# Weight bounds moved from GpSimd to VectorE, a bias moved into TensorE, and a reordered expert stage in a graph and mixture-of-experts kernel

**Trace summary.** How to read it: one execution, slowest core, us unless ns; L and a number is a source line. 1 busy time by engine, 2 the same in 40 slices (tenths; PEclk the granted TensorE clock), 3 DMA queues, 4 the chain that set the end, 5 groups by cost and what they waited for, 6 DMA issues and landing times. The chain is left out here.

```text
span 3181.9 us, 55441 instructions
## 1 busy us (share of the span) xinstructions
PE 2998.3 (94%) x17989; PEld 1694.3 (53%) x17989; DVE 1990.0 (63%) x5193; ACT 927.7 (29%) x2064; POOL 268.5 (8%) x380
## 2 busy tenths in 40 slices
PE   6999996789999999999999999999999999988998
PEld 4777774344444444444444444444444444446776
DVE  8999997655555555555554555555466666667776
ACT  4898887011111111111111111111111111116554
POOL 0000000840000000000000000000000000004342
PEclk9999987899999999999999999999999999998999
DMA  4333324322222212222222222222222222211000
GB/s 129 92 92 92 92 82 125 112 85 71 71 71 71 71 61 70 71 71 71 71 71 71 71 71 71 69 68 67 69 82 82 82 82 82 82 37 44 21 24 26
DMA packets 136730, 233.87 MB, mean 74 GB/s; under 512 B 12805, under 2 KB 107140, under 8 KB 136610
## 3 DMA queue, kind: packets, MB, share of 16 engines
q1 hardware_dynamic: 131666, 217.53, 21.1%
q0 software_dynamic: 4944, 14.81, 1.7%
HBM read 186.58 MB, written 45.74 MB: 73 GB/s over the span
## 5 line engine op out<-in xcount | busy, mean ns | idle before, releaser
L1637 PE MATMUL bank<-tab,region 128*128 128x512 f16 x9604 | 2151.5, 381 | 13.9 <-DVE tab L949 13.6
L1637 PEld LDWEIGHTS bank<-tab,region 128*128 128x128 fp8e4 x9604 | 941.8, 98 | 1071.8 <-DVE tab L949 17.8
L1288 ACT ACTIVATE tab<-later 128x539 fp8e4<-128x539 uint8 x588 | 336.1, 675 | 1.9 <-DVE later L866 1.9
L1050 DVE SCALAR_TENSOR_TENSOR region<-bank,c_back,later 128x256 f32<-128x256 f32 x196 | 94.8, 484 | 360.5 <-PE bank L1595 360.5
L833 DVE TENSOR_SCALAR region<-iota_w,src_col,src_w 128x540 bf16<-128x540 int16 x858 | 310.8, 415 | 0.4 <-issue 0.3
L1391 ACT ACTIVATE sd<-mv,eps_c 128x1 f32<-128x1 f32 x196 | 57.8, 295 | 833.0 <-DVE mv L1057 833.0
L1045 DVE TENSOR_TENSOR region<-bank,region 128x256 f16<-128x256 f32 x196 | 83.3, 425 | 283.0 <-ACT region L1387 283.0
L1387 ACT ACTIVATE region<-bank 128x256 f16<-128x256 f32 x196 | 75.1, 383 | 584.8 <-PE bank L1585 584.8
L695 POOL DMA_DIRECT2D region<-in_x x49 | 26.4, 540 | 2116.5 <-DVE tab L1075 2115.1
L1720 PE MATMUL bank<-tab 128*128 128x384 f16 (+1 forms) x816 | 139.5, 326 | 30.4 <-DVE tab L1147 26.8
L1595 PE MATMUL bank<-later,region 128*128 128x256 f16 x1176 | 161.7, 274 | 0.9 <-DVE region L1045 0.9
(11 more groups left out here) (237 smaller groups left out, 2709.0 us busy)
## 6 DMA issues: line engine op xcount, KB each, us to landing
region<-adjacency SPq DMA_DIRECT2D x196, 784.0 KB, 4.3
adjacency<-tab SPq DMA_DIRECT2D x12, 3136.0 KB, 13.6
region<-in_x POOLq DMA_DIRECT2D x48, 128.0 KB, 2.3
out<-region SPq DMA_DIRECT2D x48, 128.0 KB, 1.7
tab<-in_x SPq DMA_DIRECT2D x1, 6016.0 KB
dstf<-in_L_ffn_W POOLq DMA_DIRECT2D x16, 256.0 KB, 3.7
srcf<-in_L_ffn_W POOLq DMA_DIRECT2D x16, 256.0 KB, 3.9
tab<-in_L_ffn_W SPq DMA_DIRECT2D x4, 512.0 KB, 5.2
```

Source lines behind the costliest of these rows:

```text
L1050: tile_own.done(v.scalar_tensor_tensor(out=Z, in0=bank[4][:, 0:D], scalar=c_back[:, ds(n, 1)], in1=bias[:], op0=ALU.mult, op1=ALU.add))
L1288: ins = a.activation(stage[h][:, :, slot, f * LANES:f * LANES + n], counts[:, :, 0:n], ACT.Copy, saturate=False)
L1637: ins = mm(acc[a][:, :], A_s[:, a, m, :], tab[:, here + m, :], start=m == 0, stop=m == T - 1)
```

**Old kernel.**

| | before |
|---|---|
| median of 3 runs | 3183.35 us (3171.54 to 3184.22) |
| profiled execution, its own time | 3183.52 us |
| profiled execution, span | 3181.9 us |
| TensorE busy | 2998.3 us (94%) |
| VectorE busy | 1990.0 us (63%) |
| ScalarE busy | 927.7 us (29%) |
| GpSimd busy | 268.5 us (8%) |

**Computes.**

```python
x = x + gnn(layernorm(x), src, dst, ...)                  # 4 layers
x = x + ffn(layernorm(x)[None], ...)[0]                   # 8 experts, top 2, B = 1

def gnn(x, rows, cols, W_in, b_in, Wl, bl, Wg, bg, gamma, beta):
    deg = segment_sum(1, rows) + 1.0; dinv = rsqrt(deg)
    h = x @ W_in + b_in
    for l in range(4):
        msg = segment_sum((h * dinv)[cols], rows) * dinv
        ctx = mean(h, axis=0) @ Wg[l] + bg[l]
        z = relu((h + msg) @ Wl[l] + bl[l] + ctx)
        h = (z - mean(z)) * rsqrt(var(z) + EPS) * gamma[l] + beta[l]
    return h

def ffn(x, Wr, br, W1, b1, W2, b2, gamma, beta):
    logits = mean(x, axis=1) @ Wr + br
    w = softmax(softmax(logits) * scale)                  # scale from a capacity
    top_w, top_i = top_k(w, 2); top_w = softmax(top_w)
    y = sum over the two experts e of top_w * (gelu(x @ W1[e] + b1[e]) @ W2[e] + b2[e])
    return layer_norm(y + x) * gamma + beta
```

**Patch.**

- The residual rows no longer get the second bias on GpSimd. TensorE adds it as one more matmul of 256 columns ahead of each `down` product, from three bf16 parts of the scaled bias (`b2_rows`, small VectorE operations once). GpSimd keeps the inverse roots and the addition of the last beta.
- The expert weights are no longer squared and summed on GpSimd. ScalarE issues their reads (2 x 16 pieces of 256 KB) in the first layer, and VectorE takes the largest absolute value of a piece with one reduction, in two of every three tiles of that layer. The bounds come from these maxima. For this the first layer is written apart from the loop over layers.
- The normalized rows `xf` are made by ScalarE instead of VectorE and kept four groups deep. In the expert stage the second and third transposes of the next group come ahead of the second `down`, and their splits after `up` 5 instead of at the end.
- At the start `x` comes in six pieces with a semaphore each, ahead of most of the other parameters, which come in one transfer each instead of four; `bl + bg` is added at the start of the layers. In the routing the transposes, the first expert's weights and the softmax of two values are ordered anew.

```diff
@@ -491,7 +498,8 @@
 
         def layers(eng, one):
 
-            with eng.Fori(0, LAYERS - 1) as l:
+            one(0, 0, False)
+            with eng.Fori(1, LAYERS - 1) as l:
                 one(l, l * T, False)
             one(LAYERS - 1, (LAYERS - 1) * T, True)
 
@@ -513,21 +521,20 @@
                              v[full:full + rest * P].rearrange("(r e) -> r e", e=P)).then_inc(edges_in, 16)
                 sp.dma_start(raw[rest:rest + 1, CH - 1, 0:NE - full - rest * P],
                              v[full + rest * P:NE].rearrange("(r e) -> r e", r=1)).then_inc(edges_in, 16)
+            sp.wait_ge(raw_set, 2)
+            sp.dma_start(X[:, 0, :], x[0:P, :]).then_inc(x0_in, 16)
             sp.dma_start(Win_s[:], W_in.rearrange("(k p) f -> p k f", p=P)).then_inc(wts_in, 16)
             sp.dma_start(bin_s[:], b_in.rearrange("(o f) -> o f", o=1).to_broadcast([P, D])).then_inc(wts_in, 16)
-            for s, v in ((gam, gamma), (bet, beta), (blg, bl), (bg_s, bg)):
-                for l in range(LAYERS):
-                    sp.dma_start(s[:, l, :], v[l:l + 1, :].to_broadcast([P, D])).then_inc(wts_in, 16)
+            for c in range(MLOOP):
+                t, n = 1 + c * XT, XT if c < MLOOP - 1 else XT - 1
+                sp.dma_start(X[:, t:t + n, :], x[t * P:(t + n) * P, :].rearrange("(t p) f -> p t f", p=P)).then_inc(x_in[c], 16)
+            sp.dma_start(X[0:LAST, T - 1, :], x[(T - 1) * P:N, :]).then_inc(x_in[MLOOP - 1], 16)
+            for s, v in ((gam, gamma), (bet, beta), (blg, bl)):
+                sp.dma_start(s[:], v.rearrange("(o l) f -> o l f", o=1).to_broadcast([P, LAYERS, D])).then_inc(wts_in, 16)
             sp.dma_start(Wr_s[:], Wr.rearrange("(k p) e -> p k e", p=P)).then_inc(wts_in, 16)
             sp.dma_start(br_s[:], br.rearrange("(o e) -> o e", o=1)).then_inc(wts_in, 16)
             sp.dma_start(fgam[:], fgamma.rearrange("(o f) -> o f", o=1).to_broadcast([P, D])).then_inc(wts_in, 16)
             sp.dma_start(fbet[:], fbeta.rearrange("(o f) -> o f", o=1).to_broadcast([P, D])).then_inc(wts_in, 16)
-
-
-            sp.wait_ge(raw_set, 2)
-            sp.dma_start(X[:, 0, :], x[0:P, :]).then_inc(x0_in, 16)
-            sp.dma_start(X[:, 1:T - 1, :], x[P:(T - 1) * P, :].rearrange("(t p) f -> p t f", p=P)).then_inc(x_in, 16)
-            sp.dma_start(X[0:LAST, T - 1, :], x[(T - 1) * P:N, :]).then_inc(x_in, 16)
 
 
             def write(h, m0, width):
@@ -542,7 +549,9 @@
             sp.wait_ge(a_written[1], 16 * (MLOOP + 1))
 
             def layer_weights():
+                sp.dma_start(bg_s, bg.rearrange("(o l) f -> o l f", o=1).to_broadcast([P, LAYERS, D])).then_inc(wl_in, 16)
                 sp.dma_start(Wl_s, Wl.rearrange("l (k p) f -> p l k f", p=P)).then_inc(wl_in, 16)
+                sp.dma_start(b1_all[:], b1.rearrange("e (p c) -> p e c", c=FC)).then_inc(b1_in, 16)
                 sp.dma_start(Wg_s, Wg.rearrange("l (k p) f -> p (l k) f", p=P)).then_inc(wl_in, 16)
 
             def fast():
@@ -640,54 +652,6 @@
 
 
             pool.wait_ge(tab_ready, T)
-
-            width = SCAN // EX
-            pieces = [w.rearrange("e (p c) f -> p e (c f)", p=P)[:, :, c * width:(c + 1) * width]
-                      for w in (W1, W2) for c in range(D * FF // P // width)]
-            each = len(pieces) // 2
-
-            def fetch(c):
-                if c > 1:
-                    pool.wait_ge(scan_done, c - 1)
-                if c < len(pieces):
-                    nc.gpsimd.dma_start(scan_s[c % 2].rearrange("p (e c) -> p e c", e=EX),
-                                        pieces[c]).then_inc(scan_in[c % 2], 16)
-                else:
-                    nc.gpsimd.dma_start(scan_s[c % 2][:, 0:EX * FC].rearrange("p (e c) -> p e c", c=FC),
-                                        b1.rearrange("e (p c) -> p e c", c=FC)).then_inc(scan_in[c % 2], 16)
-
-            def square(x):
-                own.done(nc.gpsimd.tensor_tensor(x, x, x, ALU.mult))
-                own.hold()
-
-            def total(sums, width, to):
-                while width > 1:
...
-            for m in sums:
-                own.done(nc.gpsimd.memset(m, 0.0))
-            own.wait()
-            fetch(0)
-            for c in range(len(pieces)):
-                fetch(c + 1)
-                m = sums[c // each]
-                hold(pool, scan_in[c % 2], (c // 2 + 1) * 16)
-                square(scan_s[c % 2])
-                if c:
-                    pool.wait_ge(scan_done, c)
-                nc.gpsimd.tensor_tensor(m, m, scan_s[c % 2].rearrange("p (e c) -> p e c", e=EX),
-                                        ALU.add).then_inc(scan_done, 1)
-            hold(pool, scan_done, len(pieces))
-            hold(pool, scan_in[0], (len(pieces) // 2 + 1) * 16)
-            for k, m in enumerate(sums):
-                total(m, width, e_lim[:, k * EX:(k + 1) * EX].unsqueeze(2))
...
@@ -703,23 +667,17 @@
                 hold(pool, pool_ffn, t + 1)
                 nc.gpsimd.tensor_tensor(rs[0:r, :], sd[0:r, :], half_c[0:r, :], ALU.pow).then_inc(frstd_ready, 1)
 
-            def residuals(t):
+
+            def add_beta(t):
                 r = rows(t)
-                if t >= 3 * SUP:
-                    pool.wait_ge(y_taken, t - 3 * SUP + 1)
                 hold(pool, xf_ready, t + 1)
-                nc.gpsimd.tensor_tensor(xfb[0:r, t % (3 * SUP), :], xf_s[0:r, t % (2 * SUP), :], b2c[0:r, :],
-                                        ALU.add).then_inc(pre_done, 1)
-                nc.gpsimd.tensor_tensor(H[0:r, t, :], H[0:r, t, :], fbet[0:r, :], ALU.add).then_inc(pre_done, 1)
-            hold(pool, ew_ready, 1)
-            for t in range(2 * SUP):
-                residuals(t)
-            for i in range(GR + 1):
-                for u in range(SUP):
-                    if 0 <= (i - 1) * SUP + u < T:
-                        rsqrt((i - 1) * SUP + u)
-                    if (i + 2) * SUP + u < T:
-                        residuals((i + 2) * SUP + u)
@@ -790,8 +748,6 @@
             own.done(v.tensor_scalar(src_w[:].bitcast(I32), field[:], 23, None, ALU.logical_shift_left))
             own.wait()
 
-            dve.wait_ge(wts_in, WTS)
-            own.done(v.tensor_tensor(blg[:], blg[:], bg_s[:], ALU.add))
             own.done(v.tensor_scalar(mean_last[:], mean_w[:], valid[:, T - 1:T], None, ALU.mult))
             own.wait()
 
@@ -836,7 +792,7 @@
                         hot_rows(0)
                     if at == 1:
 
-                        dve.wait_ge(x_in if k else x0_in, 32 if k else 16)
+                        dve.wait_ge(x_in[i] if k else x0_in, 32 if k and i == MLOOP - 1 else 16)
                         x_own.done(v.bn_stats(xst[:], X[:, m, :]))
                     if at == 2:
                         x_own.hold()
@@ -990,6 +947,8 @@
                                                 in1=Wx[:, 0, l, :, :], op0=ALU.mult, op1=ALU.subtract))
             own.wait()
             dve.sem_inc(wx_ready, 1)
+            own.done(v.tensor_tensor(blg[:], blg[:], bg_s, ALU.add))
+            own.wait()
 
 
             tile_own = Steps(dve, dve_tile)
@@ -1043,6 +1003,10 @@
                         moments(t - 1)
                     dve.wait_ge(uT_copied, n + 2)
                     v.tensor_tensor(uT[:, 1, :, :], T3[3], uT[:, 0, :, :], ALU.subtract).then_inc(uT_split, 1)
+                    if first and a in (1, 2):
+                        dve.wait_ge(scan_in[a - 1], i * 16 + 16)
+                        v.tensor_reduce(w_lim[:, ds(i + (a - 1) * 2 * EX, 1)], scan_s[a - 1], AX, ALU.max,
+                                        apply_absolute_value=True).then_inc(scan_done, 1)
                     if late:
                         normal(t - 1)
 
@@ -1081,19 +1045,27 @@
 
                     dve.wait_ge(tab_ready, (l + 2) * T)
                     dve.sem_inc(hsum_ready, 1)
+                if first:
+                    dve.wait_ge(scan_done, 2 * LOOP + 2)
+                    v.tensor_tensor(e_lim[:, 0:2 * EX], w_lim[:, 0:4 * EX:2], w_lim[:, 1:4 * EX:2],
+                                    ALU.max).then_inc(lim_set, 1)
+                    dve.wait_ge(b1_in, 16)
+                    v.tensor_reduce(e_lim[:, 2 * EX:], b1_all[:], AX, ALU.max, apply_absolute_value=True).then_inc(lim_set, 1)
             layers(dve, one)
             dve.wait_ge(xsum, T)
             dve.sem_inc(hsum_ready, 1)
+            v.scalar_tensor_tensor(out=off_all[:], in0=mv_all[:, :, 0], scalar=-1.0, in1=rstd_all[:], op0=ALU.mult,
+                                   op1=ALU.mult).then_inc(off_set, 1)
 
 
             own = Steps(dve, dve_route)
 
-            dve.wait_ge(lim_root, 1)
-            own.done(v.tensor_scalar(e_bound[:], e_root[:, 0:2 * EX], TINY, None, ALU.max))
+            dve.wait_ge(lim_sum, 1)
+            own.done(v.tensor_scalar(e_bound[:], bank[6][:, 0:2 * EX], TINY, None, ALU.max))
             own.wait()
@@ -1134,13 +1106,6 @@
```

(230 more changed lines are left out.)

30 lines of the change are left out of this document (9 added, 21 removed).

**After the run.** Change in run time: -1.6%.

| | before | after |
|---|---|---|
| median | 3180.54 us (3171.54 to 3184.22, 4 runs) | 3128.72 us (3127.85 to 3129.62, 4 runs) |
| ratio | | 0.9841, 95% interval 0.9819 to 0.9864 |
| profiled execution, span | 3181.9 us | 3126.2 us |
| TensorE busy | 2998.3 us (94%) | 2993.5 us (96%) |
| VectorE busy | 1990.0 us (63%) | 1943.7 us (62%) |

What follows compares the result with a forecast made beforehand. From 562 us on, the layers and expert stage were taken to run at TensorE's pace, so its waits counted. Terms: -26 -3 -4 -26 +5.7 -2 +2 = -53 us, giving 3130 us, 8 times in 10 between 3114 and 3150.

Steps and rivals of the forecast that it cites:

- The start of the layers: Seven tiles where TensorE waits 28.5 us for VectorE, slowed by GpSimd's large operations: 26 us off.
- the wait for the context: Start of the layers: 8.9 us wait behind four weight splits, 6.54 us falling to about 3.3: 3 us off.
- the 26: Start of the layers: microseconds taken off TensorE's 28.5 us of waits ahead of the transposes in seven tiles.
- The new maxima: First layer: new reductions in two of three tiles fall into VectorE's idle time, unseen by TensorE: 0.
- The danger that I named: First layer: VectorE waits for scan reads; 32 tiles at 2 us return 64 us, 3194 us; chance of slower 0.02.
- The start of the kernel: Kernel start: 1.23 us addition leaves VectorE's chain and the 2.78 us wait for x goes: 4 us off.
- The first weights: Ahead of the expert stage: the earlier first weight split takes about 2 of the 3.6 us wait.
- The expert stage: Third-split wait 26 us off, bias matmuls 5.7 us back, bias-row operations about 2 us back; 18 us looked for.
- the wait for the split of each group's third tile: Expert stage: 26.8 us in 15 groups; split now comes more than two products early: 26 us off.
- the small operations that make the bias rows: Expert stage: ten or so operations ahead of the second weights' split give back about 2 us.
- The bias matmul: Expert stage: 0.116 us each, 49 times, 5.7 us added, all on the path.

**Why the prediction of 3130 us was right, and which of its steps were not.**

**The main cause.** Before, GpSimd squared and summed all expert weights while the first layer began, and VectorE's operations beside it took up to four and a half times as long. VectorE stood between two steps of TensorE in every tile, so TensorE waited. With the scan alone taken off GpSimd the kernel took 3140.12 us against 3182.07, 42 us of the 52 that the change brings. With GpSimd's operations alone put back into the changed kernel 30 us came back (3159.04 us); with the reads alone put back 0.2 us did. VectorE's groups in the kernel before, 570 to 670 us (busy, mean ns of one):

```profile
L1063 DVE TENSOR_TENSOR region<-region,layer_rows 128x256 f32<-128x256 f32 x6 | 9.1, 1512 | 0.3 <-DVE region L1061 0.2
L954 DVE SCALAR_TENSOR_TENSOR later<-region,valid,later 128x256 f32<-128x256 f32 x6 | 8.4, 1403 | 0.7
L1053 DVE TENSOR_SCALAR region<-region 128x256 f32<-128x256 f32 x6 | 8.0, 1326 | 0.2
L1050 DVE SCALAR_TENSOR_TENSOR region<-bank,c_back,later 128x256 f32<-128x256 f32 x6 | 2.9, 484 | 20.2 <-PE bank L1595 20.2
L1055 DVE BATCH_NORM_STATS2 st<-region 128x6 f32<-128x256 f32 x6 | 2.6, 428 | 0.6
```

The first three read only SBUF, and the first two of them two tiles of it; they take 1326 to 1512 ns on average, where the changed kernel has 426 for the first, 485 for the second and 293 for the third. The last two, one of which reads PSUM (`bank`) and one SBUF tile, the other a single SBUF tile for its statistics, take 484 and 428 ns, as undisturbed. That selection fits a port that two engines share. The Trainium skill, SBUF — State Buffer, section "SBUF: two separate sides", states it so: VectorE and GpSimd have one pair of ports in common, held by one of them for a whole instruction, and VectorE needs it where it runs in a two-port mode, or where it reads two SBUF inputs beside a GpSimd operation that reads SBUF. The trace agrees for the operations on two SBUF inputs (1512 and 1403 ns) and for the one with PSUM (484 ns). The third row has one SBUF input and was held too, 1326 ns; by that rule it would have to run in a two-port mode, which no run here shows. That the port is the reason is thus argued from which rows slowed down; that GpSimd's operations are the cause is shown by putting them back.

**The start of the layers, right in mechanism, too small in size.** In seven tiles TensorE waited 28.5 us for VectorE; I took 26 us off for them, and 3 us for the wait for the context (the product with the mean of the rows, behind four splits of weights on VectorE). The points of the two timelines say 39.5 us (from 8.9 to 48.4 us ahead) and 4.9 us: the four splits went from 6.54 to 2.74 us, where I had put 3.3, and four small operations ahead of them from 1.73 to 0.71 us. The mis-sized term is the 26: the list of waits counts the idle time before a tile's transposes only. The tiles themselves came every 15.2 to 19.6 us from the first to the seventh, and every 11.45 us without the scan: 3.8 to 8.2 us a tile, not 4. The rest, some 11 us, lies in matmuls behind the waits that took longer. The ten behind the second tile's transposes took 4.01 us before and take 2.32 us now. TensorE was granted 0.89 of its clock on the mean from 560 to 690 us, so for a part of that stretch the level of 1.2 GHz, and 1.00 in the changed kernel, 2.4 GHz throughout:

```profile
560.00:690.00 130.00, 99.15 (x426) 45.81 (x427) 82.91 (x113) 11.36 (x31) 103.50 (x108) 0.89 0.36 105
```

```profile
560.00:690.00 130.00, 130.00 (x651) 64.04 (x650) 69.56 (x176) 17.66 (x45) 0.00 (x0) 1.00 0.26 84
```

These are the stretch, and then the busy time and number of instructions of TensorE, its weight loads, VectorE, ScalarE and GpSimd, the granted clock, the DMA share and GB/s; first before, then after. TensorE got 426 matmuls done in 130 us, and 651 after.

**The new maxima cost nothing.** I had put the new reductions over the expert weights at 0, in VectorE's idle time. From the eighth tile on both kernels keep the same pace (48.4 us ahead, and 49.1 at the last layer), though VectorE took 0.68 us more in two of three tiles of the first. The danger that I named, VectorE standing still until the reads come, did not appear.

**The start of the kernel, right.** I took 4 us off for an addition and a wait for `x` that leave VectorE's chain; the changed kernel is 4.0 us ahead at the end of the first stage.

**The first weights, half in size and wrong in its reason.** I took 2 us off TensorE's 3.6 us wait for the split of the first weights. Between the last layer and the first `up` the changed kernel gains 0.9 us, but that wait is 4.4 us, so the 0.9 come from elsewhere in the routing.

**The expert stage, wrong in size.** From its first `up` on I had 18 us (26 off for the wait for the split of each group's third tile, 5.7 back for the bias matmuls, 2 back for the small operations that make the bias rows); it is 5.7 us, as the changed kernel is 50.0 us ahead at the first `up` and 55.7 at the end. The wait did go, from 26.8 us to 2.1. Two terms were mis-sized:

- The bias matmul. I priced it like one of a row of 24, 0.116 us, 5.7 us for 49. Without the 49 matmuls the kernel took 3115.32 us, 13.4 us less, which is 0.27 us for each; the timeline shows 0.30 to 0.31 us, about 15 us by that. It reads three rows instead of 128 and has its 256 columns like the others, but it stands alone between matmuls of another kind, and the next one starts 0.21 us behind it. Seven of the 49 stand behind the first `up` of the sixteenth group, 2.2 us by that, so they account for the 1.8 us that the changed kernel loses there.
- The second group. Before, its first `up` waited 3.9 us and the first `down` behind it not at all. Now that `up` still waits 2.1 us, the first `down` waits 5.9 us for the split of the second weights, and the 24 matmuls behind that wait took 4.25 us instead of 2.79. The ten small operations that make the bias rows stand ahead of that split in VectorE's order from 2838.29 to 2842.30 us, though ScalarE's half was done at 2840.29, so at least 2.2 us of the 5.9 are theirs. The changed kernel falls 5.8 us back in that group, where I had 2 us back and the 3.9 us wait gone. This, and not the bias matmul, is the larger part of the miss in the first two groups.

The reason given for the vanished wait was also only a part. I put all of it down to the new order of transposes and splits. With the old order put back into the changed kernel the wait was 9.7 us, and the time 3133.58 us, 4.9 us more than with the new one. So 17 of the 26.8 us went without the new order, and it took the last 7.6. The scan is not what took the 17: with the scan alone changed the wait was 26.4 us. What is left are ScalarE making the normalized rows instead of VectorE, GpSimd no longer adding the bias rows beside VectorE, and TensorE's group being longer by three bias matmuls. With an extra addition on GpSimd in each tile, in the old order, the wait was 11.9 us instead of 9.7 and the kernel took 3137.37 us, 3.8 more, so GpSimd's load beside VectorE is probably one part; the parts were not told apart.

That the total came out within 1.3 us of the forecast is luck: the start of the layers gave 15.4 us more than I had, the expert stage 12.6 us less and the first weights 1.1 us less. These are from the two profiled executions, 55.7 us apart; the medians are 51.8 us apart, against 53 forecast from a starting value of 3183.35 us where the median is 3180.54.

What stays open: GpSimd's operations alone brought back 30 us, where changing the scan alone saved 42. The added operations came back to back and were over at 629 us, where the scan's large operations ended at 673, and they met fewer tiles (between 540 and 700 us five waits of TensorE, 16.6 us, not seven of 28.5); whether that is all of the difference was not tried.

**What to carry to other kernels.**

An engine that is busy 8% of the time, and for which TensorE does not wait, can still cost 42 us: look at the mean of another engine's operation in a stretch where the two run together and in one where they don't (1512 against 426 ns here), before adding up waits. Where TensorE is the limit, take the gain from the pace of whole tiles at either side of a disturbance, since the recorded waits leave out the slower matmuls after them (28.5 us of waits, 39.5 us by the pace of the tiles). Price a lone matmul by where it stands, not by its columns (0.31 against 0.116 us here). Before reordering what an engine does, look at what it gains from work moved off it: of the 26.8 us wait, 17 went without the new order.

**What the runs showed of the hardware.**

- VectorE beside GpSimd's 128x512 f32 operations (1.05 and 1.27 us each): operations that read only SBUF up to 1.5 us on the mean of a line, instead of 0.29 to 0.49, but the statistics (BATCH_NORM_STATS2) 0.43 us as ever; operations with a PSUM input 0.41 to 0.48 us, as ever. The plain `max` against 0, one SBUF input and no tile beside it, took 1326 ns, where the changed kernel has 293: not only operations on two inputs are held.
- 32 more reads of 256 KB issued by GpSimd in the same stretch, with the DMA share there at 0.56 to 0.58, left TensorE at a clock of 1.00; the kernel's median was 0.2 us higher, within the spread of its runs.
- A bf16 matmul of 3 rows and 256 columns between fp16 and fp32 ones costs 0.30 to 0.31 us by the timeline and 0.27 us by the medians; one of 24 fp16 ones with 128 rows costs 0.116 us.
